# Turning and reciprocal loading two steps later, and the score order of three-unit slots changed, in the cross-attention phase of a decoder layer

## The chip, the cores and the metric

One NeuronCore of one Trainium2 chip runs the whole layer in one launch. The metric is the device time in microseconds (us). The kernel before took 1785.72 us, the median of three runs (1777.26 to 1786.11). The profiled execution, from which all rows below come, took 1788.69 us.

## The reference, cut to what matters

The layer is post-norm: self-attention, cross-attention to a context, a mixture-of-experts feed-forward, each followed by a layer norm. The change lies in the cross-attention:

```python
q = (text_hidden @ Wq).reshape(B, T_text, 16, 128).transpose(0, 2, 1, 3)   # B=32, T_text=56
k = (vision_tokens @ Wk).reshape(B, 1500, 8, 128).transpose(0, 2, 1, 3)    # repeated for 16 heads
scores = jnp.einsum('bhtd,bhsd->bhts', q, k) / scale
attn = softmax(where(mask, scores, -inf))
out = jnp.einsum('bhts,bhsd->bhtd', attn, v)       # then @ Wo, + residual, layer norm
```

Per batch there are 16 heads x 56 queries = 896 rows of scores over 1500 keys.

## The kernel before, in words

The weights of keys and values are folded into the queries and the output projection, so the scores are q times the raw context (128 wide). Every fp32 product is made of three matmuls on a high and a low part.

The phase goes through 16 pairs of batches. A pair has four **slots**: slots 0 and 1 are the two parts of the first batch's rows (four and three **units** of 128 rows), slots 2 and 3 those of the second. So even slots have four units and odd ones three. A slot has 12 **steps**, and the 1500 keys are cut into 12 **chunks** of 125. The order of every engine is written out by hand as a loop over the 48 steps of a pair; each engine takes its instructions strictly in that order, and semaphores tie the engines together. The pieces:

- **Scores.** `fill` (L846, TensorE) makes 128 rows x 500 keys in three matmuls into one of three score banks, so a unit takes three fills. `scores` (L1021, VectorE) adds the mask, keeps the row maximum and writes to `p`; `shifts` (L1036) makes the exponent's bias after a unit's third fill; `exps` (L946, ScalarE) runs Exp over the unit's 1500 keys and sums them. In an even slot there is one fill a step; in an odd slot there are nine, at steps 0, 1, 2, 4, 5, 6, 8, 9 and 10.
- **Turning.** `turn` (L861, TensorE) transposes a chunk of a slot `TURN_LAG` = 15 steps after the slot's step of that number: a slot's chunk 0 is turned at step 3 of the next slot. Each chunk takes three 128x128 transposes. For an even slot the fourth unit goes another way: `turn_blocks` (L1042, VectorE) transposes it in 32x32 blocks at step 5 of its own slot, 16 DMAs that SyncE issues (`move_blocks`, L790) move the blocks to `keyed`, and ScalarE copies a chunk of it into the turn bank (L938).
- **Splitting.** `p_round` (L929, ScalarE) casts the turned chunk to its high part (L943), `p_rest` (L1053, VectorE) makes the low part (L1056). There are three turn banks and three buffers of each part.
- **Weighing.** `weigh` (L873, TensorE) multiplies the chunk with the values, two steps after it was turned, and waits for `p_rest`. Its first matmul is L889.
- **Reciprocals.** `reciprocals` (L1059, VectorE, step 3 of the next slot) inverts the row sums, `store_rden` (L952, ScalarE's queue, step 4) stores them to HBM, `load_rden` (L959, ScalarE's queue, step 11) waits until they have landed there and loads them back, spread over all partitions. `scale_out` (L1066, VectorE, step 4 of the slot after) scales the result with them, `oT_round` (L968, ScalarE, step 5, in odd slots) casts it, GpSimd subtracts, and `project` (L899) and `norm` follow.

`p` has one buffer for even and one for odd slots, so a fill may write a row only when the slot two before has been turned there: the wait on `turned` in `scores` (L1029). GpSimd splits queries, context and values of later batches; SyncE's one queue issues their loads and the block moves in program order (`sync`, L766).

Of the kernel before, what the change touches and what calls it, by code (L numbers as in the profile page):

```python
# [48 lines left out]
CH = 12  # L49
# [4 lines left out]
FILLS = 3  # L54
FW = CTX // FILLS
# [575 lines left out]
def phase_b(nc, D, semaphore, edge, opening, M_hi, M_lo, q_in, cT_in, ident, const_loaded):  # L631
    with ExitStack() as ctx:
# [14 lines left out]
        score_bank = [ps(f"score{j}") for j in range(FILLS)]  # L647
# [52 lines left out]

        CONSTS = 1
        STEPS = SLOTS * CH
        TURN_LAG = CH + 3
        PV_LAG = TURN_LAG + 2


        RDEN_AT, STORE_AT, LOAD_AT = 3, 4, 11
        SCALE_AT, ROUND_AT = 4, 5
        LATE_SLOTS, LOAD_LATE, SCALE_LATE = range(2), 2, 3
        PROJECT_AT, NORM_AT, NORM_OUT_AT = CH + 10, CH + 11, 2 * CH + 8  # L710
        BLOCKS_AT = 5
        MOVES = 16 * QUADS * QUADS
        OT_OPS = 2
# [8 lines left out]
        def units(slot):  # L722
            return UNITS[slot % 2]
# [5 lines left out]
        def fills_at(n):  # L729

            slot, k = n // CH, n % CH
            count = FILLS * units(slot)
            return [(slot, m) for m in range(count) if m * CH // count == k]

        def slot_before(i, slot, k):

# [106 lines left out]
        def tensor(pe):  # L843
            def fill(i, slot, m, first):

                u, j, b = m // FILLS, m % FILLS, slot // 2  # L846
                n = FILLS * unit0[slot] + m
                if m == 0 and slot % 2 == 0:
                    pe.wait_ge(q_split, 2 * (2 * i + b + 1))
                    pe.wait_ge(cT_split, 2 * (2 * i + b + 1))  # L850
                if not (first and n < FILLS):
                    pe.wait_ge(fill_taken, PFILLS * i + n - FILLS + 1)
                out = score_bank[j][:, 0:FW]
                keys = slice(j * FW, (j + 1) * FW)
                rows = slice(WIDE * (slot % 2) + 128 * u, WIDE * (slot % 2) + 128 * (u + 1))
                pe.matmul(out, q_hi[b][:, rows], cT_hi[b][:, keys], start=True, stop=False)  # L856
                pe.matmul(out, q_hi[b][:, rows], cT_lo[b][:, keys], start=False, stop=False)  # L857
                pe.matmul(out, q_lo[b][:, rows], cT_hi[b][:, keys], start=False, stop=True).then_inc(fill_done, 1)  # L858

            def turn(i, n, first):  # L860

                slot, c = n // CH, n % CH
                if first and n == 0:
                    pe.wait_ge(const_loaded, 16 * CONSTS)
                if c == 0:
                    pe.wait_ge(exp_done, PUNITS * i + unit0[slot + 1])
                if not (first and n < 3):
                    pe.wait_ge(lo_done, STEPS * i + n - 2)
                for u in range(1 - slot % 2, units(slot)):
                    mm = pe.transpose(turn_bank[n % 3][0:CK, u * 128:(u + 1) * 128],  # L870
                                      p[slot % 2][:, u, c * CK:(c + 1) * CK], ident[:])
                mm.then_inc(turned, 1)

            def weigh(i, n, first):

                slot, c = n // CH, n % CH
                b, w = slot // 2, 128 * units(slot)
                if c == 0:
                    if first and slot < 2:
                        pe.wait_ge(*opening.taken[slot])  # L880
                    else:
                        pe.wait_ge(oT_done, OT_OPS * (SLOTS * i + slot - 1))
                    if slot == 1 and not first:
                        pe.wait_ge(z_done, i)
                    pe.wait_ge(c_split, 2 * (2 * i + b + 1))
                pe.wait_ge(lo_done, STEPS * i + n + 1)
                out = out_bank[slot % 2][:, 0:w]
                hi, lo = c_hi[:, b, c * CD:(c + 1) * CD], c_lo[:, b, c * CD:(c + 1) * CD]
                pe.matmul(out, hi, pT_hi[:, n % 3, 0:w], start=(c == 0), stop=False)  # L889
                pe.matmul(out, hi, pT_lo[:, n % 3, 0:w], start=False, stop=False)  # L890
                pe.matmul(out, lo, pT_hi[:, n % 3, 0:w], start=False, stop=(c == CH - 1)).then_inc(pv_done, 1)  # L891

            def project(i):

                pe.wait_ge(oT_lo_done, 2 * (i + 1))
                for h in range(XH):
                    terms = ((oT_hi, M_hi), (oT_hi, M_lo), (oT_lo, M_hi))
                    for n, (o, M) in enumerate(terms):
                        mm = pe.matmul(out_bank[1][0:PAIR, 0:F], o[:, h].rearrange("p b q -> p (b q)"), M[:, h, :],  # L899
                                       start=(h == 0 and n == 0), stop=(h == XH - 1 and n == len(terms) - 1))  # L900
                mm.then_inc(proj_done, 1)

            def lag_step(i, n, first, last=False):
                if at := lagging(i, n, TURN_LAG, first, last):
                    turn(*at, first)
                if at := lagging(i, n, PV_LAG, first, last):
                    weigh(*at, first)
                if n == PROJECT_AT and not first:
                    project(i - 1)

            def pair_pe(i, first=False):
                for n in range(STEPS):
                    for slot, m in fills_at(n):
                        fill(i, slot, m, first)
                    if first:
                        query_last(*heads_at(n))
                    lag_step(i, n, first)

            query_last = opening.tensor(pe)
            query_last(*HEADS_AHEAD)  # L920

            pair_pe(0, first=True)
            for i in range(1, NPAIR):
                pair_pe(i)
            return lambda n: lag_step(END, n, False, last=True), lambda: project(END)

        def scalar(act):
# [47 lines left out]
            def exp_step(i, n, first, last=False):  # L975

                if at := lagging(i, n, 1, first, last):
                    for slot, m in fills_at(at[1]):
                        if m % FILLS == FILLS - 1:
                            exps(at[0], slot, m // FILLS)  # L980

            def lag_step(i, n, first, last=False):
                if at := lagging(i, n, TURN_LAG, first, last):
                    p_round(*at, first)
                if n % CH == STORE_AT and (at := lagging_slot(i, n, 1, first, last)):
                    store_rden(*at)
                if at := slot_due(i, n, 1, LOAD_AT, first, last, LOAD_LATE):
                    load_rden(*at)
                if (at := slot_due(i, n, 2, ROUND_AT, first, last, SCALE_LATE)) and at[1] % 2:
                    oT_round(*at)  # L990
# [28 lines left out]
        def vector(dve):  # L1019
            def scores(i, slot, m, first):  # L1020

                u, j, b = m // FILLS, m % FILLS, slot // 2
                waits = [(fill_done, PFILLS * i + FILLS * unit0[slot] + m + 1)]
                if m == 0 and slot % 2 == 0:
                    waits.append((mask_ready, 2 * i + b + 1))
                if u == 1 - slot % 2 and not (first and slot < 2):

                    waits.append((turned, CH * (SLOTS * i + slot - 2) + (j + 1) * (CH // FILLS)))
                wait_apart(dve, (const_loaded, 16 * CONSTS), *waits)  # L1029
                keys = slice(j * FW, (j + 1) * FW)  # L1030
                dve.tensor_tensor_reduce(out=p[slot % 2][:, u, keys], in0=score_bank[j][:, 0:FW],  # L1031
                                         in1=mask_add[:, b, keys], scale=1.0, scalar=-3.0e38,
                                         op0=ALU.add, op1=ALU.max,
                                         accum_out=top[:, slot % 2, u, j:j + 1]).then_inc(fill_taken, 1)

            def shifts(i, slot, u):  # L1036

                dve.wait_ge(fill_taken, PFILLS * i + FILLS * (unit0[slot] + u + 1))
                dve.tensor_scalar(top_min[:], top[:, slot % 2, u, :], -float(X_SCALE), None, ALU.mult, ALU.min,
                                  accum_out=shift[:, slot % 2, u:u + 1]).then_inc(shift_done, 1)  # L1040

# [62 lines left out]
            def fill_step(i, n, first):  # L1104
                for slot, m in fills_at(n):
                    scores(i, slot, m, first)
                    if m % FILLS == FILLS - 1:
                        shifts(i, slot, m // FILLS)

            def lag_step(i, n, first, last=False):  # L1110
                if at := lagging(i, n, TURN_LAG, first, last):
# [1115 lines left out]
```

## Time and profile before

| | |
|---|---|
| median of three runs | 1785.72 us (1777.26 to 1786.11) |
| profiled execution, and its span | 1788.69 us, 1786.8 us |
| TensorE (PE) busy | 1678.9 us, 94% |
| VectorE (DVE), ScalarE (ACT), GpSimd (POOL) busy | 70%, 58%, 37% |
| cross-attention, first fill to last weigh | 180.2 to 1574.0 us of the span |

All times in the rows are microseconds from the span's start, or durations in microseconds. PE and PEld are TensorE's matmuls and weight loads. `SPq` and `ACTq` are instructions that only the engine's sequencer handles, such as the issue of a DMA. Idle time is that of the named engine just before the instruction, and after `<-` stands who ended it.

### The profile page before, as it was taken

To read this page: it belongs to the slowest core of one execution; us is meant where nothing else is said; L and a number is where in the kernel's file an instruction comes from. 1 tells how busy PE (TensorE), PEld (TensorE's weight loads), DVE (VectorE), ACT (ScalarE), POOL (GpSimd) and SP (SyncE) were. 2 spreads that over 40 slices of the span, in tenths; PEclk is the share of its full clock that TensorE was granted. 3 is DMA by queue.
4 is the path that set the end of the run, shared out by engine and by line. 5 is a ranking of instruction groups with operands and counts; after the bars stand their busy time and mean duration, and the time that the engine had idled before them with its cause. 6 is when DMAs were issued, how large, how long until landed. Compare 5 with 4: busy or idle time off the path is not lost.

```text
span 1786.8 us, 28843 instructions
## 1 busy us (share of the span) xinstructions
PE 1678.9 (94%) x9650; PEld 1494.5 (84%) x9650; DVE 1245.4 (70%) x3410; ACT 1031.2 (58%) x2101; POOL 665.0 (37%) x417
## 2 busy tenths in 40 slices
PE   7999698999999999999999999999999999999996
PEld 7998687878888888988888888788888888888985
DVE  5645476777777778777777777777777676847547
ACT  4444265566666666666556666566666566644542
POOL 1210423343344444433333333343333444164535
PEclk9999898999999999999999999999999999999999
DMA  5234532434343433434243434343434342531433
GB/s 190 93 121 146 187 90 64 90 78 92 80 84 84 84 82 79 92 76 102 62 83 88 111 73 96 75 91 80 87 76 86 79 84 50 113 99 46 121 91 100
DMA packets 127438, 165.52 MB, mean 93 GB/s; under 512 B 45214, under 2 KB 106304, under 8 KB 127168
## 3 DMA queue, kind: packets, MB, share of 16 engines
q1 hardware_dynamic: 85360, 140.67, 31.0%
q10 hardware_dynamic: 38912, 14.80, 4.5%
q0 software_dynamic: 3024, 8.26, 1.7%
q8 instruction: 76, 1.25, 0.5%
q14 instruction: 66, 0.54, 0.2%
HBM read 113.62 MB, written 24.89 MB: 78 GB/s over the span
## 4 chain that ended last, share of the span: by engine, by line
PE 48%; DMA 15%; SPq 12%; DVE 11%; ACT 6%; issue 6%; POOL 1%; ACTq 1%; POOLq 0%; DVEq 0%
SPq L799 12%; DMA rden_store<-b_rden 10%; PE b_turn L870 6%; PE b_out L899 5%; PE b_out L889 4%; PE a_bank L347 4%; PE b_out L890 4%; PE b_out L891 4%; PE b_score L856 4%; PE b_score L858 4%; PE b_score L857 4%; DMA b_keyed<-b_by_block 3%; ACT b_pT_hi L943 2%; ACT b_p L949 2%; DVE b_by_block L1051 2%
## 5 line engine op out<-in xcount | busy, mean ns | idle before, releaser
L1056 DVE TENSOR_TENSOR b_pT_lo<-b_turn,b_pT_hi 125x512 fp32r<-125x512 f32 (+1 forms) x768 | 477.0, 622 | 333.4 <-ACT b_pT_hi L943 331.1
L943 ACT CAST b_pT_hi<-b_turn 125x512 fp32r<-125x512 f32 (+1 forms) x768 | 408.1, 532 | 255.0 <-PE b_turn L870 242.5
L1031 DVE CUSTOM_DVE_ANT_0 b_p<-b_score,b_mask_add 128x500 f32<-128x500 f32 x672 | 449.0, 668 | 30.2 <-PE b_score L858 18.7
L889 PE MATMUL b_out<-b_pT_hi,b_c_hi 125*128 125x512 f32 (+1 forms) x768 | 351.4, 458 | 74.1 <-DVE b_pT_lo L1056 73.4
L870 PEld LDWEIGHTS b_turn<-ident,b_p 128*125 128x125 f32 x2304 | 372.3, 188 | 56.7
L870 PE MATMUL b_turn<-ident,b_p 128*125 128x128 f32 x2304 | 379.8, 274 | 0.0
L949 ACT ACTIVATE b_p<-b_p,b_shift 128x1500 f32<-128x1500 f32 x224 | 347.7, 1552 | 47.8 <-DMA rden_store<-b_rden 45.7
L1197 POOL TENSOR_TENSOR b_oT_over<-b_oT,b_oT_hi 128x896 fp32r<-128x896 f32 x32 | 67.7, 2115 | 586.9 <-ACT b_oT_hi L973 549.6
L890 PE MATMUL b_out<-b_pT_lo,b_c_hi 125*128 125x512 f32 (+1 forms) x768 | 284.3, 370 | 0.0
L891 PE MATMUL b_out<-b_pT_hi,b_c_raw_over 125*128 125x512 f32 (+1 forms) x768 | 283.9, 370 | 0.0
L856 PE MATMUL b_score<-b_cT_hi,b_q_hi 128*128 128x500 f32 x672 | 265.3, 395 | 0.3 <-DVE b_cT_lo L1142 0.3
L858 PE MATMUL b_score<-b_cT_hi,b_q_lo 128*128 128x500 f32 x672 | 263.2, 392 | 0.0
L857 PE MATMUL b_score<-b_cT_lo,b_q_hi 128*128 128x500 f32 x672 | 262.4, 390 | 0.0
L889 PEld LDWEIGHTS b_out<-b_pT_hi,b_c_hi 125*128 125x128 f32 x768 | 147.1, 191 | 88.8 <-DVE b_pT_lo L1056 61.0
L938 ACT COPY b_turn<-b_keyed 125x128 f32<-125x128 f32 x384 | 103.5, 270 | 203.3 <-PE b_turn L870 136.8
L891 PEld LDWEIGHTS b_out<-b_pT_hi,b_c_raw_over 125*128 125x128 f32 x768 | 146.3, 190 | 18.0
L858 PEld LDWEIGHTS b_score<-b_cT_hi,b_q_lo 128*128 128x128 f32 x672 | 127.9, 190 | 25.9
L890 PEld LDWEIGHTS b_out<-b_pT_lo,b_c_hi 125*128 125x128 f32 x768 | 147.9, 193 | 0.0
L857 PEld LDWEIGHTS b_score<-b_cT_lo,b_q_hi 128*128 128x128 f32 x672 | 129.7, 193 | 15.2
L856 PEld LDWEIGHTS b_score<-b_cT_hi,b_q_hi 128*128 128x128 f32 x672 | 127.7, 190 | 15.6 <-issue 0.6
L1161 POOL TENSOR_SCALAR b_c_hi<-b_c_raw 125x1536 fp32r<-125x1536 f32 x32 | 47.3, 1480 | 227.3 <-DMA b_c_raw<-in_ctx 227.2
L1163 POOL TENSOR_TENSOR b_c_raw_over<-b_c_raw,b_c_hi 125x1536 fp32r<-125x1536 f32 x32 | 111.4, 3482 | 2.7
(253 smaller groups left out, 2584.3 us busy)
## 6 DMA issues: line engine op xcount, KB each, us to landing
b_keyed<-b_by_block SPq DMA_DIRECT2D x512, 48.0 KB
cT_in<-in_ctxT SPq DMA_DIRECT2D x32, 750.0 KB, 6.8
b_c_raw<-in_ctx SPq DMA_DIRECT2D x32, 750.0 KB
q_store<-a_fold_in_or_q_stage SPq DMA_DIRECT2D x16, 896.0 KB, 4.2
q_in<-q_store SPq DMA_DIRECT2D x32, 448.0 KB, 3.8
b_rden_all<-rden_store ACTq DMA_DIRECT2D x32, 256.0 KB, 3.5
b_rden_all<-rden_store ACTq DMA_DIRECT2D x32, 192.0 KB, 3.8
b_mask_in<-in_mask SPq DMA_DIRECT2D x32, 187.5 KB, 5.1
```

Of the source, the lines that this page charges most:

```text
L799: sp.dma_start(keyed[32 * r:32 * (r + 1), a, :], by_block[32 * a:32 * (a + 1), r].rearrange("q c j -> q (c j)")).then_inc(keyed_loaded, 16)
L856: pe.matmul(out, q_hi[b][:, rows], cT_hi[b][:, keys], start=True, stop=False)
L857: pe.matmul(out, q_hi[b][:, rows], cT_lo[b][:, keys], start=False, stop=False)
L858: pe.matmul(out, q_lo[b][:, rows], cT_hi[b][:, keys], start=False, stop=True).then_inc(fill_done, 1)
L870: mm = pe.transpose(turn_bank[n % 3][0:CK, u * 128:(u + 1) * 128], p[slot % 2][:, u, c * CK:(c + 1) * CK], ident[:])
L889: pe.matmul(out, hi, pT_hi[:, n % 3, 0:w], start=(c == 0), stop=False)
L890: pe.matmul(out, hi, pT_lo[:, n % 3, 0:w], start=False, stop=False)
L891: pe.matmul(out, lo, pT_hi[:, n % 3, 0:w], start=False, stop=(c == CH - 1)).then_inc(pv_done, 1)
L943: act.copy(pT_hi[:, n % 3, 0:w], turn_bank[n % 3][0:CK, 0:w]).then_inc(hi_done, 1)
L949: act.activation(row, row, ACT.Exp, bias=shift[:, slot % 2, u:u + 1], scale=float(X_SCALE), accum_out=den[:, slot % 2, u:u + 1]).then_inc( ...
L1031: dve.tensor_tensor_reduce(out=p[slot % 2][:, u, keys], in0=score_bank[j][:, 0:FW], in1=mask_add[:, b, keys], scale=1.0, scalar=-3.0e38, o ...
L1056: dve.tensor_tensor(pT_lo[:, n % 3, 0:w], turn_bank[n % 3][0:CK, 0:w], pT_hi[:, n % 3, 0:w].bitcast(F32), ALU.subtract).then_inc(lo_done, 1)
```

## The change

The constants that set the steps become (the lags of the last group follow from `TURN_LAG`):

```diff
-        TURN_LAG = CH + 3
+        TURN_LAG = CH + 5
         PV_LAG = TURN_LAG + 2
-        RDEN_AT, STORE_AT, LOAD_AT = 3, 4, 11
-        SCALE_AT, ROUND_AT = 4, 5
+        RDEN_AT, STORE_AT, LOAD_AT = 3, 4, 1
+        SCALE_AT, ROUND_AT = 6, 7
-        PROJECT_AT, NORM_AT, NORM_OUT_AT = CH + 10, CH + 11, 2 * CH + 8
+        PROJECT_AT, NORM_AT, NORM_OUT_AT = CH + 12, CH + 13, 2 * CH + 10
...
+        def fill_of(slot, m):
+            if slot % 2 == 0:
+                return m // FILLS, m % FILLS
+            return ((0, 0), (0, 1), (1, 0), (0, 2), (1, 1), (1, 2), (2, 0), (2, 1), (2, 2))[m]
...
-                u, j, b = m // FILLS, m % FILLS, slot // 2
+                (u, j), b = fill_of(slot, m), slot // 2
...
-                out = score_bank[j][:, 0:FW]
+                out = score_bank[m % FILLS][:, 0:FW]
...
-                if at := slot_due(i, n, 1, LOAD_AT, first, last, LOAD_LATE):
+                if at := slot_due(i, n, 2, LOAD_AT, first, last, LOAD_LATE):
                     load_rden(*at)
```

`turn`, `p_round` and `p_rest` now come at step 5 of the next slot for chunk 0; `weigh`, `scale_out`, `oT_round`, `project` and the norm move by two steps with them. `reciprocals`, `store_rden` and `turn_blocks` stay at steps 3, 4 and 5. `load_rden` moves from step 11 of the next slot to step 1 of the one after. In odd slots the third fill of unit 0 moves from step 2 to step 4, behind the first fill of unit 1, so ScalarE's Exp of unit 0 moves from step 3 to step 5; those of units 1 and 2 stay at steps 7 and 11. `scores`, `shifts` and `exps` take unit and keys from `fill_of` in the same way. The phases before and after the cross-attention are not edited.

On ScalarE, an odd slot of the kernel before from the first chunk of the even slot before it: L938 and L943 are a chunk's copy and cast, L949 is Exp, L956 the store of the reciprocals, L973 the cast of the scaled result.

```order
L938 COPY b_turn<-b_keyed 125x128
L943 CAST b_pT_hi<-b_turn 125x512
L949 ACTIVATE b_p,b_den<-b_p,b_shift 128x1500
L938 COPY b_turn<-b_keyed 125x128
L943 CAST b_pT_hi<-b_turn 125x512
L956 DMA rden_store<-b_rden 128x4x1
L938 COPY b_turn<-b_keyed 125x128
L943 CAST b_pT_hi<-b_turn 125x512
L973 CAST b_oT_hi<-b_oT 128x16x56
L938 COPY b_turn<-b_keyed 125x128
L943 CAST b_pT_hi<-b_turn 125x512
```

Two chunks stand here between the cast of the result and the next Exp. The same place of the changed kernel, where the lines are ten higher:

```order
L966 DMA rden_store<-b_rden 128x4x1
L948 COPY b_turn<-b_keyed 125x128
L953 CAST b_pT_hi<-b_turn 125x512
L959 ACTIVATE b_p,b_den<-b_p,b_shift 128x1500
L948 COPY b_turn<-b_keyed 125x128
L953 CAST b_pT_hi<-b_turn 125x512
L948 COPY b_turn<-b_keyed 125x128
L953 CAST b_pT_hi<-b_turn 125x512
L983 CAST b_oT_hi<-b_oT 128x16x56
L959 ACTIVATE b_p,b_den<-b_p,b_shift 128x1500
L948 COPY b_turn<-b_keyed 125x128
L953 CAST b_pT_hi<-b_turn 125x512
```

The store now stands ahead of chunk 0, and behind chunk 2 the cast of the result and the Exp of unit 1 follow each other directly, ahead of chunk 3.

On ScalarE, the place of the load of the reciprocals (L965) at the end of an odd slot, in the kernel before:

```order
L938 COPY b_turn<-b_keyed 125x128
L943 CAST b_pT_hi<-b_turn 125x512
L965 DMA b_rden_all<-rden_store 128x512
L949 ACTIVATE b_p,b_den<-b_p,b_shift 128x1500
L938 COPY b_turn<-b_keyed 125x128
L943 CAST b_pT_hi<-b_turn 125x512
```

And in the changed kernel:

```order
L959 ACTIVATE b_p,b_den<-b_p,b_shift 128x1500
L948 COPY b_turn<-b_keyed 125x128
L953 CAST b_pT_hi<-b_turn 125x512
L948 COPY b_turn<-b_keyed 125x128
L953 CAST b_pT_hi<-b_turn 125x512
L975 DMA b_rden_all<-rden_store 128x512
L948 COPY b_turn<-b_keyed 125x128
L953 CAST b_pT_hi<-b_turn 125x512
```

The Exp of unit 2 has moved ahead of the load by two chunks, and the load stands between two chunks.

## Rows read from the trace of the kernel before

**Rows 1.** Stretches: pairs 1 to 14, and pair 9; length, engines' busy time, granted clock, DMA.

```profile
272.60:1468.90 1196.30, 1143.55 (x6470) 1015.39 (x6469) 885.48 (x2507) 746.59 (x1429) 466.90 (x238) 0.98 0.39 84
...
958.20:1039.10 80.90, 80.13 (x463) 71.49 (x462) 63.35 (x180) 53.34 (x103) 32.80 (x17) 1.00 0.39 87
```

**Rows 2.** Waits of the whole span: total us, times, longest us.

```profile
ACT b_turn L938 <- DMA b_keyed<-b_by_block: 60.2, 26, 15.0
...
PE b_out L889 <- DVE b_pT_lo L1056: 73.4, 66, 13.7
...
ACT b_p L949 <- DMA rden_store<-b_rden: 45.7, 14, 4.7
```

**Rows 3.** ScalarE in order of time, around a store of reciprocals: start, us, what.

```profile
856.86 0.38 ACTq L956 DMA_DIRECT2D rden_store<-b_rden  x1
```

**Rows 4.** ScalarE, the load of the same reciprocals.

```profile
870.87 0.33 ACTq L965 DMA_DIRECT2D b_rden_all<-rden_store  x1
871.24 1.54 ACT L949 ACTIVATE b_p<-b_p,b_shift 128x1500 f32<-128x1500 f32 x1 [3.94 <-DMA rden_store<-b_rden]
```

**Rows 5.** TensorE in order of time, the first weigh behind a load of reciprocals.

```profile
280.70 0.80 PE L889 MATMUL b_out<-b_pT_hi,b_c_hi 125*128 125x512 f32 x1 [3.54 <-DVE b_pT_lo L1056]
```

**Rows 6.** TensorE, the last such weigh of the 14.

```profile
1558.93 0.50 PE L889 MATMUL b_out<-b_pT_hi,b_c_hi 125*128 125x512 f32 x1 [0.94 <-DVE b_pT_lo L1056]
```

**Rows 7.** Stretches with a low granted clock, first and last of seven.

```profile
275.00:290.00 15.00, 11.46 (x49) 9.60 (x48) 7.66 (x24) 6.88 (x13) 13.46 (x7) 0.77 0.11 20
1388.00:1400.00 12.00, 9.08 (x41) 7.89 (x42) 8.33 (x24) 7.16 (x15) 11.75 (x6) 0.86 0.19 23
```

**Rows 8.** All engines in order of time, start of turning in slot 1 of pair 6.

```profile
723.77 0.49 PE L870 MATMUL b_turn<-ident,b_p 128*125 128x128 f32 x3
...
724.62 0.49 PE L870 MATMUL b_turn<-ident,b_p 128*125 128x128 f32 x3
...
725.99 1.55 ACT L949 ACTIVATE b_p<-b_p,b_shift 128x1500 f32<-128x1500 f32 x1
...
726.15 0.49 PE L870 MATMUL b_turn<-ident,b_p 128*125 128x128 f32 x3
...
727.53 0.27 ACT L938 COPY b_turn<-b_keyed 125x128 f32<-125x128 f32 x1
727.68 0.49 PE L870 MATMUL b_turn<-ident,b_p 128*125 128x128 f32 x3
727.83 0.59 ACT L943 CAST b_pT_hi<-b_turn 125x512 fp32r<-125x512 f32 x1
...
727.92 0.48 PE L889 MATMUL b_out<-b_pT_hi,b_c_hi 125*128 125x512 f32 x1
...
728.44 0.69 DVE L1056 TENSOR_TENSOR b_pT_lo<-b_turn,b_pT_hi 125x512 fp32r<-125x512 f32 x1 [0.97 <-ACT b_pT_hi L943]
...
729.38 0.49 PE L870 MATMUL b_turn<-ident,b_p 128*125 128x128 f32 x3
729.46 0.20 DVE L1088 SCALAR_TENSOR_TENSOR b_oT<-b_rden_all,b_out 128x48 f32<-128x48 f32 x1
729.58 0.67 DVE L1031 CUSTOM_DVE_ANT_0 b_p<-b_score,b_mask_add 128x500 f32<-128x500 f32 x1
...
729.69 0.94 ACT L973 CAST b_oT_hi<-b_oT 128x896 fp32r<-128x896 f32 x1 [0.49 <-DVE b_oT L1088]
...
730.17 0.68 DVE L1056 TENSOR_TENSOR b_pT_lo<-b_turn,b_pT_hi 125x512 fp32r<-125x512 f32 x1
730.39 0.49 PE L870 MATMUL b_turn<-ident,b_p 128*125 128x128 f32 x3
```

**Rows 9.** SyncE's queue in slot 2 of pair 7: the load ahead of the block moves, their first.

```profile
840.06 0.33 SPq L774 DMA_DIRECT2D cT_in<-in_ctxT  x1
841.96 1.15 SPq L799 DMA_DIRECT2D b_keyed<-b_by_block  x2
```

**Rows 10.** VectorE, the block transposes: min/median/max in ns, first and last start.

```profile
L1051 DVE STREAM_TRANSPOSE b_by_block<-b_p x32: 1767/1768/1771, 193.7 to 1527.7; 128x1536 f32<-128x1536 f32 x32
```

More of the change, by code:

```diff
@@ L733, in fills_at, with last_fill @@
             return [(slot, m) for m in range(count) if m * CH // count == k]
+        def fill_of(slot, m):
+            if slot % 2 == 0:
+                return m // FILLS, m % FILLS
+            return ((0, 0), (0, 1), (1, 0), (0, 2), (1, 1), (1, 2), (2, 0), (2, 1), (2, 2))[m]
+        def last_fill(slot, u):
+            return max(m for m in range(FILLS * units(slot)) if fill_of(slot, m)[0] == u)
         def slot_before(i, slot, k):
@@ L978, in exp_step @@
                     for slot, m in fills_at(at[1]):
-                        if m % FILLS == FILLS - 1:
-                            exps(at[0], slot, m // FILLS)
+                        u, j = fill_of(slot, m)
+                        if j == FILLS - 1:
+                            exps(at[0], slot, u)
             def lag_step(i, n, first, last=False):
@@ L1020, in scores @@
             def scores(i, slot, m, first):
-                u, j, b = m // FILLS, m % FILLS, slot // 2
+                (u, j), b = fill_of(slot, m), slot // 2
                 waits = [(fill_done, PFILLS * i + FILLS * unit0[slot] + m + 1)]
@@ L1030, in scores @@
                 keys = slice(j * FW, (j + 1) * FW)
-                dve.tensor_tensor_reduce(out=p[slot % 2][:, u, keys], in0=score_bank[j][:, 0:FW],
+                dve.tensor_tensor_reduce(out=p[slot % 2][:, u, keys], in0=score_bank[m % FILLS][:, 0:FW],
                                          in1=mask_add[:, b, keys], scale=1.0, scalar=-3.0e38,
@@ L1036, in shifts @@
             def shifts(i, slot, u):
-                dve.wait_ge(fill_taken, PFILLS * i + FILLS * (unit0[slot] + u + 1))
+                dve.wait_ge(fill_taken, PFILLS * i + FILLS * unit0[slot] + last_fill(slot, u) + 1)
                 dve.tensor_scalar(top_min[:], top[:, slot % 2, u, :], -float(X_SCALE), None, ALU.mult, ALU.min,
@@ L1106, in fill_step @@
                     scores(i, slot, m, first)
-                    if m % FILLS == FILLS - 1:
-                        shifts(i, slot, m // FILLS)
+                    u, j = fill_of(slot, m)
+                    if j == FILLS - 1:
+                        shifts(i, slot, u)
             def lag_step(i, n, first, last=False):
```

## The prediction

> **What bounds the kernel now.** I read the shares of the engines first, then stretches, then waits, then single places in order of time. TensorE is the bound: over pairs 1 to 14 it is busy 1143.55 of 1196.30 us [rows 1]. That is 85.45 us a pair, while pair 9, with no clock loss and 0.8 us idle, takes 80.90. The reader is to see that the work itself is some 80.1 us a pair, and that 14 times the difference, about 74 us, is all that these pairs can give back. It is lost in two ways: idle time of TensorE, and a clock at its lower level after some of it.
>
> The idle time has one line. TensorE waits 73.4 us at L889, the first weighing of a chunk, for the low part from VectorE [rows 2]. VectorE waits for ScalarE's cast, and ScalarE for two things outside: for the blocks of the fourth unit (60.2 us, 26 times) and for the stored reciprocals to land (45.7 us, 14 times) [rows 2].
>
> The second is the larger for TensorE. A store issued at 856.86 [rows 3] is waited for until 870.87, 14.0 us later, and ScalarE stands still for 3.94 us, with the Exp of unit 2 queued behind the load and the next chunk behind the Exp [rows 4]. TensorE then waits at the weighing of chunk 9 of slot 2: 14 times, the first 3.54 us and the last 0.94 [rows 5, 6], together 33.3 us. Only the loads of slot 2 do this. Those of slot 0 come later by the projection of the pair before, which TensorE runs in between.
>
> [...] Over 15 us the mean is 0.77, so 15 x 0.23 = 3.4 us are lost; over 12 us it is 0.86, 1.7 us [rows 7]. Three of the seven are of the first size and four of the second: 17 us.
>
> The other 26.4 us of the 73.4 (less 13.7 and 33.3) are the first three chunks of even slots, where the blocks came late. One more drop of the clock (1.7 us) follows one of these. The 13.7 us [rows 2] are the first pair's, where the blocks are late because SyncE is still busy with the phase before.
>
> **The change part by part.**
>
> Load of reciprocals. From store to load are now nine steps instead of seven. Seven gave 14.0 - 3.94 = 10.1 us before ScalarE began to wait [rows 3, 4]. Two steps more are about 3.1 to 3.4 us (turn to turn 1.53 us, 1.70 with a chunk of four units [rows 8]), and the store is issued a little sooner because it no longer stands behind chunk 0 and an Exp. That makes about 14 us or more, against a longest landing of 10.1 + 4.7 = 14.8 us. What is left is under 1 us, and behind the load now stands a chunk, not an Exp of 1.54 us [rows 4]. I count the whole 33.3 and the 17 us of clock as gone. The bound from the other side: a store that lands as much later as the load was moved gives nothing back.
>
> [...]
>
> Blocks. `turn_blocks` stays at step 5 while the copies from `keyed` move by two steps, 3.1 us. The 60.2 us in 26 waits include one of 15.0 [rows 2]; the others average 1.8, so nearly all end. SyncE's queue speaks against it: GpSimd's splits, which gate the load ahead of the block moves of slot 2, also start two steps later, because the values' load waits for weighing. That load was issued at 840.06 and the moves began at 841.96 [rows 9], so SyncE had about 1.6 us to spare against 3.1; but the new wait below, in slot 1, delays the blocks too. I take the 26.4 + 1.7 us as gone, and of the first pair's 13.7 only 1 us, for two fills that can run ahead of it. The other end: 1.5 us of lateness left in each of 16 slots, 24 us.
>
> Odd slots, ScalarE. This is the price. Exp of unit 0 now follows chunk 0 at step 5, chunk 1 is at step 6, and at step 7 chunk 2, the cast of the result and the Exp of unit 1 follow each other. Before, chunks 3 and 4 stood in between. I set 0 at the end of chunk 0's turn and take spacings from rows 8.
> - TensorE: turn to turn is 0.85 without a fill and 1.53 with one while three-unit chunks are weighed, 1.01 and 1.70 with four units. Steps 6 to 11 have a fill except 7 and 11, so turns end at 0, 1.53, 2.38, 4.08, 5.78, 7.48 and 8.49. The weighing of a chunk is ready 0.25 before the end of the turn two later (727.92 against 728.17): chunk 1 at 3.83, 3 at 7.23, 4 at 8.24.
> - ScalarE: Exp starts at 0.88 (725.99 against 725.11). Chunk 1 follows its copy at 2.42, the cast ends at 3.31, VectorE's low part at 4.02: chunk 1's weighing waits 0.24.
> - `scale_out` ends 0.53 behind that low part (729.66 against 729.13), at 4.55. The cast of the result runs from 4.58 to 5.52; Exp and copy follow, the copy 1.54 after Exp's start. So chunk 3 is copied from 6.97, cast at 7.85, low part at 8.57, and the weighing at 8.62. TensorE, 0.24 late, was ready at 7.47: a wait of 1.15.
> - Chunk 4: a score and a low part (729.58 to 730.85, 1.27 us) later, at 9.84 against 8.24 + 1.39 = 9.63: 0.2.
>
> Together 1.6 us a slot, 32 slots: 51 us. The method put on the order before gives 0.25 for chunk 2, where the trace has 0.4 in most pairs, so it is good to a few tenths. Bounds: nothing, if ScalarE is ahead, and 2.4 us a slot if each Exp's hand-over costs as much again as its misfit.
>
> Even slots, VectorE. The block transposes (1.77 us [rows 10]) now stand behind chunk 0 and not chunk 2, and the scaling behind them at step 6, not ahead. A chunk of four units, cast late by an Exp, comes just before. The slot had 0.1 us to spare at the tightest; I take 0.15 us a slot, 5 us, between 0 and 0.35.
>
> Projection, norm and the second half of the reciprocals' way keep their distances. The two steps more at the end have less work each and cost nothing: the same turns and weighings stand there without fills. The order of fills in odd slots moves no matmul count; the new wait on `turned` sits at step 4, in the same step as the turn, as it did at step 2.
>
> The sum, against 1788.69: - 33.3 - 17 - 26.4 - 1.7 - 1 + 51 + 5 = - 23, so 1765. The profiled run was 3 us above the median, hence 1762.
>
> **Rivals.**
> - The burst on ScalarE is hidden, since a chunk's slack turns out larger than my 2.1 to 2.8 us from turn to weighing: 1762 - 51 = 1711. For it: ScalarE is busy only 746.59 of 1196.30 us [rows 1]. Against it: the same slack was used up before, at chunk 2.
> - The burst costs half as much again, 2.4 us a slot: 1762 + 25 = 1787. For it: a wait delays the scaling and the cast behind it too.
> - The stores still land late, because the values' load, also two steps later, meets them: half of the 50 us stays, 1787.
> - The new waits drop the clock: 32 waits, each 1.7 us, + 54: 1816, slower. It decides from 14 of the 32 on (23 / 1.7). For it: seven waits of 2.4 us or more did so. Against it: none of 1.6 us or less did.
> - The load's wait is not the cause: the Exp of 1.54 us behind it [rows 4] would hold chunk 9 anyway. Then the 50 us stay: 1812. [...]
>
> **How the numbers follow.** My forecast 0.48 (1745 to 1776), burst hidden 0.20, burst half as dear again 0.13, late stores 0.07, clock 0.10, load not the cause 0.02. A difference under 0.5% (1776.8 to 1794.6 is the same) cannot be told from none here. Faster: 0.48 + 0.20 = 0.68; the same: 0.13 + 0.07 = 0.20; slower: 0.12. The range goes from the hidden burst, 1711, to 1792, beyond the two cases at 1787; the clock and the load not being the cause are left out.
>
> **What would show it.** ScalarE's waits for the store gone or under 5 us, those for the blocks down to the first pair's 10 to 15 us. No wait of TensorE at chunk 9 of slot 2, and a wait of about 1.2 us at chunk 3 in every odd slot, with VectorE waiting there for ScalarE behind the cast of the result and the Exp. A pair takes 83.5 us in place of 85.45. It is wrong if chunk 3 is weighed without a wait, or if the granted clock falls after it.

## The result, and the profile after

The changed kernel took 1883.05 us (median of four runs, 1880.66 to 1891.35), the kernel before 1782.38 in the same measurement: a ratio of 1.057 (95% interval 1.053 to 1.061). That is 100 us slower, where 1762 was forecast. The profiled execution took 1891.35 us.

All of it lies in pairs 1 to 14. Stretches of the changed kernel, as in [rows 1] (length, busy time of the engines, granted clock, DMA share, GB/s): all 14 pairs, 8.5 us inside pair 7, and pair 14.

```profile
268.80:1567.30 1298.50, 1159.59 (x6469) 1028.56 (x6468) 880.13 (x2511) 753.43 (x1431) 470.42 (x239) 0.95 0.40 78
...
909.00:917.50 8.50, 1.06 (x9) 0.90 (x7) 0.90 (x2) 1.79 (x3) 0.00 (x0) 0.76 0.86 8
1484.00:1567.30 83.30, 81.31 (x463) 72.01 (x462) 62.37 (x180) 53.79 (x103) 29.89 (x16) 1.00 0.39 82
```

The 14 pairs take 1298.5 instead of 1196.3 us. Pair 14 alone takes 83.3, close to the 83.5 that was expected of all. The second row is what happens in the others: for 8.5 us TensorE works 1.06 us, no engine does much, the DMA engines count as 86% busy and move 8 GB/s.

The waits of the changed kernel (total us, times, longest), against [rows 2]:

```profile
ACT b_turn L948 <- DMA b_keyed<-b_by_block: 168.1, 17, 15.5
...
PE b_out L899 <- DVE b_pT_lo L1067: 154.6, 36, 13.5
```

ScalarE's wait for the store of the reciprocals (45.7 us before) has no row any more. Its wait for the blocks was to vanish and has grown from 60.2 to 168.1 us. TensorE's wait has doubled, from 73.4 to 154.6. The trace has 13 of 7.4 to 10.0 us, together 117 us, at chunk 0 of slot 2, one in each of pairs 1 to 13, and one of 8.4 us at chunk 0 of slot 0 of pair 1. During each of the 14 the granted clock falls to 0.50 of full speed, for 6.8 or 10.2 us; that makes the mean clock of 0.95 over these pairs, from 0.98.

One of the 13, in order of time (`...` stands for lines left out). In the changed kernel, pair 7:

```profile
894.16 0.33 SPq L784 DMA_DIRECT2D cT_in<-in_ctxT  x1
894.59 12.04 SPq L809 DMA_DIRECT2D b_keyed<-b_by_block  x16
...
906.11 0.39 ACTq L966 DMA_DIRECT2D rden_store<-b_rden  x1
915.68 0.27 ACT L948 COPY b_turn<-b_keyed 125x128 f32<-125x128 f32 x1 [9.09 <-DMA b_keyed<-b_by_block]
...
917.44 0.76 PE L899 MATMUL b_out<-b_pT_hi,b_c_hi 125*128 125x512 f32 x1 [7.44 <-DVE b_pT_lo L1067]
```

The same place in the kernel before, ahead of the store in [rows 3]:

```profile
841.96 10.93 SPq L799 DMA_DIRECT2D b_keyed<-b_by_block  x16
...
854.23 0.27 ACT L938 COPY b_turn<-b_keyed 125x128 f32<-125x128 f32 x1 [1.24 <-DMA b_keyed<-b_by_block]
```

Before, the last move was issued by 852.89, the blocks were there by 854.23, and the store followed at 856.86. Now the last move is issued by 906.63 and the store at 906.11, before the moves have landed; the blocks are there only at 915.68, 9 us later. Since ScalarE takes the copy from `keyed` in its turn, the cast, VectorE's low part and the weighing stand behind it.

What is late is the news that the moves are done. For the 16 moves of this slot the trace has 256 increments of their semaphore, 16 a move, and the copy waits for the last. By its records the last data packet of the moves ended at 907.70, and 239 increments were in by 908.44. The other 17 came only from 912.63 to 915.66. The store's own 16 came from 912.46 to 915.85, and twelve of the 17 followed one of these by 0.15 to 0.21 us. Between 908 and 915.6 no packet of the moves or of the store is recorded, only 37 packets of 1500 bytes of the mask's load (SyncE's queue, q1):

```profile
DMA packets 37, 0.06 MB, mean 7 GB/s; under 512 B 0, under 2 KB 37, under 8 KB 37
...
q1 hardware_dynamic: 37, 0.06, 87.4%
```

Half of these packets took 2 us and more; the median for the same load in the kernel before, pair 7, is 0.1 us.

Another small transfer beside the store lands late as well. SyncE's store of the normed pair, issued just behind the block moves, from issue to landing, before and after:

```profile
L809 SPq DMA_DIRECT2D y_store<-b_y x16: 316/428/1373, 351.2 to 1592.6; - x16
...
DMA to landing us min/median/max: 2.2/3.2/5.7
```

```profile
L819 SPq DMA_DIRECT2D y_store<-b_y x16: 316/428/584, 353.1 to 1696.2; - x16
...
DMA to landing us min/median/max: 4.8/8.4/12.9
```

### The profile page after: what moved, and what is told of

Same layout as the page of the kernel before. It is cut to its first block, busy times and chain, and to the rows that moved or that the text cites. A ratio compares the mean times of both kernels' runs of the same rounds, so it can differ in the third digit from the quotient of the medians.

```text
span 1889.4 us, 28843 instructions
## 1 busy us (share of the span) xinstructions
PE 1697.2 (90%) x9650; PEld 1511.5 (80%) x9650; DVE 1239.5 (66%) x3410; ACT 1038.1 (55%) x2101; POOL 666.0 (35%) x417
## 4 chain that ended last, share of the span: by engine, by line
PE 49%; DMA 18%; SPq 11%; POOL 10%; DVE 5%; issue 3%; ACT 3%; POOLq 0%; ACTq 0%; DVEq 0%
SPq L809 11%; DMA b_c_raw<-in_ctx 10%; PE b_turn L880 7%; DMA b_keyed<-b_by_block 6%; PE b_out L899 5%; PE b_out L900 4%; PE b_out L901 4%; PE b_score L866 4%; PE b_score L867 4%; PE b_score L868 4%; PE a_bank L347 4%; POOL b_cT_lo L1175 3%; POOL b_c_raw_over L1175 2%; PE c_gate L1587 2%; POOL b_q_lo L1175 2%
## 5 line engine op out<-in xcount | busy, mean ns | idle before, releaser
L899 PE MATMUL b_out<-b_pT_hi,b_c_hi 125*128 125x512 f32 (+1 forms) x768 | 356.4, 464 | 155.0 <-DVE b_pT_lo L1067 154.6
L1175 POOL TENSOR_TENSOR b_cT_lo<-cT_in,b_cT_hi 128x1500 fp32r<-128x1500 f32 x31 | 106.5, 3436 | 2.6
```

Of the source, the lines that this page charges most:

```text
L1175: pool.tensor_tensor(lo, src, hi.bitcast(F32), ALU.subtract).then_inc(done, 1)
```

## The experiments

Two theories. **S**: the store of the reciprocals, 384 or 512 writes of four bytes to HBM, holds back whatever is in flight beside it; the change let it out ahead of ScalarE's wait for the blocks, into the moves. **Q**: SyncE starts the moves late, behind GpSimd's splits and the context's load, and the store plays no part. Ratios are to the kernel before, run beside on the same chip.

**The store behind chunk 0 again.**

```diff
-        RDEN_AT, STORE_AT, LOAD_AT = 3, 4, 1      # changed kernel
+        RDEN_AT, STORE_AT, LOAD_AT = 3, 5, 1
```

> The changed kernel with the store of the reciprocals at step 5 instead of 4, so that on ScalarE it stands behind chunk 0 and its wait for the blocks, as in the kernel before. Theory S (the store's small writes to HBM, issued while slot 2's block moves are in flight, hold back the moves' completion): ScalarE's longest waits for the blocks fall from about 10 us in every pair to under 4, TensorE's wait of 8 to 10 us at chunk 0 of slot 2 goes, and with it the low clock behind it; 1735 to 1800 us. Rival Q (SyncE starts the moves late, behind GpSimd's splits and the context's load; the store has nothing to do with it): unchanged within 15 us of 1883.

Measured: 1752.44 us, 0.991 (0.989 to 0.993); moving one DMA issue by one step turns 5.7% slower into 0.9% faster. Its waits:

```profile
ACT b_turn L948 <- DMA b_keyed<-b_by_block: 26.3, 9, 15.0
...
PE b_out L899 <- DVE b_pT_lo L1067: 42.0, 42, 13.0
```

The 15.0 and 13.0 are the first pair's, as before. The copy and the store in pair 7 have changed places:

```profile
840.94 0.27 ACT L948 COPY b_turn<-b_keyed 125x128 f32<-125x128 f32 x1 [1.15 <-DMA b_keyed<-b_by_block]
841.25 0.38 ACTq L966 DMA_DIRECT2D rden_store<-b_rden  x1
```

S holds; Q expected no change. The moves start as late here as in the changed kernel, 1.7 us behind the turned blocks in pairs 1 to 14.

**The store ahead, in the kernel before.**

```diff
-        RDEN_AT, STORE_AT, LOAD_AT = 3, 4, 11     # kernel before
+        RDEN_AT, STORE_AT, LOAD_AT = 1, 2, 11
```

> The kernel before with reciprocals at step 1 and their store at step 2 instead of 3 and 4, so that the store stands ahead of chunk 0 and its wait for the blocks; all lags as before. Theory S: the block moves' completion is held, ScalarE waits several us for the blocks in both halves of a pair; slower than before, 1830 to 2000 us, although the wait for the store at the load goes. Rival Q: the moves start as before, so nothing is lost and the wait at chunk 9 goes; 1725 to 1750 us.

Measured: 1907.51 us, 1.081 (1.066 to 1.096), with every lag and the order of scores as before; only the reciprocals had to come two steps sooner with their store. ScalarE waits 226.3 us for the blocks. In pair 6 the moves are issued in 10.15 us, and the store catches their end:

```profile
806.25 10.15 SPq L799 DMA_DIRECT2D b_keyed<-b_by_block  x16
...
815.70 0.38 ACTq L956 DMA_DIRECT2D rden_store<-b_rden  x1
825.47 0.27 ACT L938 COPY b_turn<-b_keyed 125x128 f32<-125x128 f32 x1 [9.33 <-DMA b_keyed<-b_by_block]
```

So the place of the store is enough by itself to make the loss, without the two steps and without the reorder.

**The store contiguous.** The load is left as it is, so rows are scaled with other rows' reciprocals and the results are not those of the layer; the amount of work is the same.

```diff
-  D["rden"][...].rearrange("a (u q) -> q (a u)", q=128)   # changed kernel
+  D["rden"][...].rearrange("a (q u) -> q (a u)", q=128)
```

> The changed kernel with the store laid out so that a partition's three or four reciprocals lie side by side in HBM: 128 writes of 12 or 16 bytes in place of 384 or 512 of 4. The load reads them in the old order, so rows are scaled with other rows' reciprocals; the work is the same. Theory S: the store lands in a third of the time or less, the moves are not held, 1730 to 1780 us. Rival Q: unchanged, 1870 to 1895 us.

Measured: 1745.52 us, 0.990 (0.983 to 0.996), with the store still at step 4, ahead of the blocks. ScalarE's wait for the blocks is one, the first pair's. The normed pair's store lands about as it did before, and the store of the reciprocals itself in 3.6 us (median, last line):

```profile
ACT b_turn L948 <- DMA b_keyed<-b_by_block: 15.0, 1, 15.0
```

```profile
L819 SPq DMA_DIRECT2D y_store<-b_y x16: 316/428/584, 339.9 to 1549.6; - x16
...
DMA to landing us min/median/max: 2.5/3.9/6.4
...
L966 ACTq DMA_DIRECT2D rden_store<-b_rden x64: 326/326/391, 207.6 to 1517.4; - x64
...
DMA to landing us min/median/max: 1.8/3.6/6.1
```

So it is the form of the store that holds the others, not that a store stands there.

**SyncE's loads behind the moves.**

```diff
-                if i < END:                        # changed kernel
-                    load_q(i + 1, 1)
-                    load_cT(i + 1, 1)
                 move_blocks(i, 1)
                 if i < END:
+                    load_q(i + 1, 1)
+                    load_cT(i + 1, 1)
                     load_mask(i + 1, 1)
```

> The changed kernel, store at step 4 as in it, with SyncE's loads of the next queries and context for slot 2 put behind the block moves of slot 2 instead of ahead. Theory S (only moves that are still in flight when the store is issued are held): the moves start some 1.6 us sooner and are issued in 10 instead of 12 to 16 us, nearly all land before the store at +70.6 us of a pair, and the wait of 8 to 10 us goes in most pairs: 1 to 2% under the kernel before. Rival Q (late start, the store plays no part): also faster, but by the 1.6 us a pair only, so still 4% over the kernel before.

Measured: 1767.66 us, 0.994 (0.991 to 0.996), a little short of the 1 to 2% expected. The store stands ahead of the blocks, but the moves are through by then; in pair 7 their last issue ends at 843.91, and the copy waits for TensorE, not for them:

```profile
833.04 10.87 SPq L809 DMA_DIRECT2D b_keyed<-b_by_block  x16
...
846.19 0.38 ACTq L965 DMA_DIRECT2D rden_store<-b_rden  x1
847.77 0.27 ACT L947 COPY b_turn<-b_keyed 125x128 f32<-125x128 f32 x1 [1.11 <-PE b_turn L879]
```

One of the long waits is left, 7.58 us at chunk 0 of slot 0 of pair 1, and it is the place where the store (295.71) still comes before the moves' last issue has ended (296.45).

So in the changed kernel Q's late start is needed for the loss. In pairs 1 to 13 the changed kernel's moves start 1.7 us or more behind the turned blocks, since the two loads stand ahead of them on SyncE's queue, and are issued in 12 to 16 us, and so reach into the store. The late start alone is not enough: with the contiguous store the moves start as late, but are issued in 10.0 to 11.2 us and are through 0.3 us or more ahead of the store. The small writes thus have a part in the slow issue too: in pair 4 of the changed kernel it stalls some 4 us at the second move, before this slot's store is out, and the store of the slot before went out 5.95 us ahead of the moves. What the late start costs without the store in the way, a few us a pair, is seen in the last experiment but one.

**The load alone.**

```diff
-        RDEN_AT, STORE_AT, LOAD_AT = 3, 4, 11     # kernel before
+        RDEN_AT, STORE_AT, LOAD_AT = 3, 4, 1
-                if at := slot_due(i, n, 1, LOAD_AT, first, last, LOAD_LATE):
+                if at := slot_due(i, n, 2, LOAD_AT, first, last, LOAD_LATE):
```

> The kernel before with the load of the reciprocals alone moved, from step 11 to step 1 of the next slot; the scaling stays at step 4, three steps behind. Both theories: ScalarE's 45.7 us of waits for the store and TensorE's 33 us at chunk 9 go with the low clock behind them; 1725 to 1745 us, unless VectorE now waits for the load at the scaling (landing 3 to 7 us against 5 us), then 1745 to 1780.

Measured: 1756.24 us, 0.994 (0.993 to 0.997). The waits for the store and those at chunk 9 are gone, as forecast (one of 0.94 us is left in the last pair), but 0.6% is a fifth of what was expected of them. Part came back at chunks 0 to 2 of slots 0 and 2, where TensorE's waits without the first pair's make 36 us instead of 25: ScalarE now waits for the blocks 31 times instead of 26.

```profile
ACT b_turn L938 <- DMA b_keyed<-b_by_block: 79.5, 31, 15.0
...
PE b_out L889 <- DVE b_pT_lo L1056: 51.6, 86, 13.7
```

The kernel before was itself faster on this chip (1766.6 us) than in the profile that the estimate used (1788.69 us). Profile against profile, pairs 1 to 14 take 1167.5 instead of 1196.3 us; run against run on one chip, the gain is 10 us, where the prediction counted 50. That difference is not fully accounted for.

**The order of scores alone.**

```diff
+        def fill_of(slot, m): ...                  # kernel before, with the new fill order
+            return ((0, 0), (0, 1), (1, 0), (0, 2), (1, 1), (1, 2), (2, 0), (2, 1), (2, 2))[m]
```

> The kernel before with the new order of scores in odd slots alone. TURN_LAG, the store, the load and all else as before. Theory: the store stays behind chunk 0, so no wait for the blocks beyond those of before; the wait at chunk 9 of slot 2 stays; the waits of 0.4 us at chunk 2 go, and since the Exp of unit 0 now follows the cast of the result directly, a wait of 0.4 to 0.9 us comes at chunk 3: within 1% of the kernel before. If the order of scores were what makes the changed kernel slow, 3 to 6% over.

Measured: 1780.8 us, 1.001 (0.998 to 1.004): no part in the loss. The waits at chunk 2 went and came back at chunk 3 (0.4 to 0.9 us, 22 us in all).

**Store behind, and the cast of the result later.**

```diff
-        RDEN_AT, STORE_AT, LOAD_AT = 3, 4, 1       # changed kernel
-        SCALE_AT, ROUND_AT = 6, 7
+        RDEN_AT, STORE_AT, LOAD_AT = 3, 5, 1
+        SCALE_AT, ROUND_AT = 6, 9
-        LATE_SLOTS, LOAD_LATE, SCALE_LATE = range(2), 2, 3
-        PROJECT_AT, NORM_AT, NORM_OUT_AT = CH + 12, CH + 13, 2 * CH + 10
+        LATE_SLOTS, LOAD_LATE, SCALE_LATE = range(2), 2, 2
+        PROJECT_AT, NORM_AT, NORM_OUT_AT = CH + 13, CH + 14, 2 * CH + 10
```

> The changed kernel with the store at step 5, behind chunk 0, and the cast of the result at step 9 instead of 7, so that chunks 3 and 4 stand between the Exp of unit 1 and it; the projection and the norm one step later, the first pair's late scaling one step less late. Theory: the 0.9 us wait at chunk 3 of every even slot (some 27 us in all with the store behind) is ScalarE's burst of cast and Exp, and goes: about 2.9% under the kernel before where the store alone gave 0.9%, with no wait of TensorE left in an undisturbed pair. Rival: the wait at chunk 3 comes from VectorE or from the Exp alone, and stays: 0.9% under, as with the store alone.

Measured: 1779.57 us, 0.999 (0.997 to 1.001): a miss in the total, though the wait at chunk 3 is gone, as the theory said. In its place 2 to 5 us of waits stand at chunk 0 of slot 2 in most pairs (44 us). The blocks are turned sooner, but GpSimd's splits start later still, and the moves wait behind the context's load, which needs them; pair 7, where the blocks were turned at 845.0:

```profile
847.86 0.33 SPq L784 DMA_DIRECT2D cT_in<-in_ctxT  x1
848.28 11.36 SPq L809 DMA_DIRECT2D b_keyed<-b_by_block  x16
```

Here Q's mechanism does set the time, and its price shows: waits of some 3 us a pair, and with the clock at 0.50 eleven times, for 3.4 or 6.8 us (0.98 in the mean), pairs 1 to 14 take 1191.4 us.

**All three.** The kernel of the last experiment, with the moves ahead of the loads as above.

> The changed kernel with all three edits: store at step 5 behind chunk 0, cast of the result at step 9 (projection and norm one step later), and SyncE's block moves of slot 2 ahead of the loads of the next queries and context. Theory: the moves start when the blocks are turned (56 instead of 59.5 us into a pair) and land before chunk 0 is turned, the store cannot meet them, and ScalarE has no burst; no wait of TensorE over 0.5 us in pairs 2 to 14 and no low clock in them; 80.3 to 81.5 us a pair, 2 to 3.5% under the kernel before. Rival: the late start of the moves with the cast at step 9 was not due to the two loads, and 3 to 4 us of waits stay at chunk 0 of slot 2: within 0.7% of the kernel before.

Measured: 1715.56 us (1711.6 to 1723.29), 0.968 (0.966 to 0.971): 3.2% under the kernel before, 1770.36 us beside it, and 8% under the changed kernel by the ratios of both to the kernel before. Pairs 1 to 14, and pair 5:

```profile
269.30:1399.00 1129.70, 1125.35 (x6469) 1005.02 (x6468) 881.73 (x2507) 747.38 (x1430) 469.38 (x239) 1.00 0.33 89
...
594.40:674.60 80.20, 80.20 (x463) 71.66 (x462) 62.98 (x180) 53.34 (x103) 33.46 (x18) 1.00 0.32 89
```

TensorE is busy 1125.35 of 1129.70 us, at full clock. Of the 74 us that the prediction read from [rows 1] as all that these pairs can give back, 1196.3 - 1129.7 = 67 us have been got. The store of the normed pair still lands late in this kernel, with a median of 9.4 us; nothing waits for it.

## Why the prediction was wrong

- **The step that failed** is one clause in the part on the load: "the store is issued a little sooner because it no longer stands behind chunk 0 and an Exp". It was counted as a gain for the load. Standing behind chunk 0 was what kept the store out of the moves: chunk 0's copy waits for them. In the sum, the waits for late blocks were a gain of 26.4 + 1.7 us; measured, they are 117 + 8.4 us beside the first pair's. Both orders were shown ahead of the prediction, with the store ahead of the copy in the second; what was not asked is which transfers are in flight at its new place. The first three experiments show each side: put it behind, the loss is gone; put it ahead in the old kernel, the loss is there; make it contiguous, the place doesn't matter.
- "Nearly all" of the waits for the blocks were to end with two steps more. They do when the store is out of the way: with the store behind chunk 0, ScalarE has 26.3 us of them left, 15.0 of them the first pair's.
- SyncE's queue was named as speaking against it, and the lateness was forecast well: 3.1 - 1.6 = 1.5 us, with 1.7 measured in most pairs. But it was priced by itself, as 1.5 us a slot. With the store ahead of the copy it is what lets the moves reach into the store, and then TensorE waits 7.4 to 10.0 us.
- The load: right in mechanism. No wait for the store is left, and none at chunk 9. Its size, 50 us, is not confirmed: moved alone, the load gave 10 us on one chip. Its 17 us of clock did come back: in pairs 1 to 14 of the kernel before the clock stands at 0.50 eight times, for 37.5 us together, which loses 18.8 us, the prediction's 17 + 1.7; with the load moved alone it stands there once, for 3.4 us.
- The burst on ScalarE: right in place and nearly in size. Pair 7 of the changed kernel, slot 1. Chunk 0's turn starts at 862.87 and takes 0.49, so its end, the zero of the sum, is 863.36:

```profile
866.96 0.49 PE L880 MATMUL b_turn<-ident,b_p 128*125 128x128 f32 x3
867.44 0.50 PE L899 MATMUL b_out<-b_pT_hi,b_c_hi 125*128 125x512 f32 x1
...
867.94 0.94 ACT L983 CAST b_oT_hi<-b_oT 128x896 fp32r<-128x896 f32 x1 [0.49 <-DVE b_oT L1099]
868.79 1.55 ACT L959 ACTIVATE b_p<-b_p,b_shift 128x1500 f32<-128x1500 f32 x1
...
868.93 0.49 PE L880 MATMUL b_turn<-ident,b_p 128*125 128x128 f32 x3
869.18 0.48 PE L899 MATMUL b_out<-b_pT_hi,b_c_hi 125*128 125x512 f32 x1
...
870.33 0.25 ACT L948 COPY b_turn<-b_keyed 125x128 f32<-125x128 f32 x1
...
870.63 0.49 PE L880 MATMUL b_turn<-ident,b_p 128*125 128x128 f32 x3
871.98 0.50 PE L899 MATMUL b_out<-b_pT_hi,b_c_hi 125*128 125x512 f32 x1 [0.86 <-DVE b_pT_lo L1067]
...
872.77 0.49 PE L880 MATMUL b_turn<-ident,b_p 128*125 128x128 f32 x3
873.17 0.50 PE L899 MATMUL b_out<-b_pT_hi,b_c_hi 125*128 125x512 f32 x1
```

  The copy of chunk 3 comes at 6.97 and its weighing at 8.62, both to the hundredth as worked out, closer than the few tenths that the method promised. The weighing of chunk 1 starts at 4.08 (worked out: 4.07) and that of chunk 4 at 9.81 (9.84). The view of the waits shows only 0.86 us of this, because it counts idle time from the modelled end of the turn's matmuls (870.63 + 0.49 + 0.86 = 871.98). Chunk 2 (868.93, 869.18) shows a weighing that waits for nothing: it starts 0.25 us behind the start of the turn. Measured by that, chunk 1 is 0.23 late, chunk 3 1.10 and chunk 4 0.15, so the slot costs 1.5 us, where 1.6 was forecast. With the store out of the way both odd slots of a pair pay it. Undisturbed pairs take 82.8 us with the contiguous store and 80.2 with all three edits, where the later cast leaves only the wait at chunk 1. The rival in which the burst is hidden is refuted.
- The first pair's wait stayed (13.5 for 13.7). Even slots were priced at 0.15 us each, 5 us in all; the waits show nothing there, and measured from the start of the turn the weighing of chunk 2 is 0.08 us late (median).
- The rival "stores still land late" had a transfer meeting the store, but the wrong way round: the store was taken for the one that suffers. The rival on the clock was not it either; in pairs 1 to 14 of the changed kernel the clock falls to 0.50 at the 14 waits of 7.4 to 10.0 us and at none of those of 0.9 us.

Without the failed step, and with 1.5 us for each of 32 odd slots and 3 us for the even ones, the sum would have been - 78 - 1 + 48 + 3 = - 28 us against 1788.69. With the store behind chunk 0 the profiled run took 1752.43, 36 us less; but it ran on another chip, where the kernel before took 1766.6, and against that the gain is 14 us. Why the two differ stays open.

How the small writes hold the others is settled in part. In pair 7 the last 17 increments of SyncE's moves came with those of ScalarE's store, 4.9 us and more behind the moves' last packet. Whether the moves' bytes were late too is not shown: the trace has the ends of the packets and the increments, and no landing of the bytes apart from them. Why the store's own writes take so long, and whether their number or their size counts (512 of 4 bytes against 128 of 16), was not told apart.

## What to carry to other kernels

When an instruction that issues a DMA is moved past another one's wait, list what is in flight on all queues at its new place: that wait may have been keeping the two apart. The store of this case had few bytes and was not small by that: 2 KB in writes of four bytes held the moves beside them for some 9 us, and laying four values side by side ended it (the load, not adapted in that run, has to follow). And once the largest wait is gone, look again at which queue is the next to be late: the store behind chunk 0 gave 0.9% alone, 0.1% with the later cast, and 3.2% when the moves came ahead of the loads as well.

## What the runs showed of the hardware that was not expected

- The DMA engines counted as 86% busy while they moved 8 GB/s, with every compute engine nearly idle: few packets, of up to 6.6 us each. A high DMA share was no sign of bandwidth.
- The wait falls off a cliff: in pairs 14 and 15 of the changed kernel the issue of the last move ended 1.2 and 0.5 us before the store was issued, and there is none of it; in pairs 1 to 13 it is 7.4 to 10.0 us. The edge is narrow: in pair 7 the store was issued 0.5 us before that end, and ScalarE waited 9.09 us for the blocks; in pair 9 of the run with the moves first it was 0.4 us before, and ScalarE waited 1.34.
